# Stage barriers by semaphores alone in a graph convolution and slice attention kernel, without GpSimd's drain

## The diff under test

All nine stage blocks get `no_gpsimd_drain=True`. In three stages whose last GpSimd results nobody on GpSimd waited for, GpSimd now waits for them by semaphore before the stage ends. `give_back` in `cleared_semaphores`, with its `nc.all_engine_barrier()`, is left as it is.

```diff
-        block = ctx.enter_context(nc.Block())
+        block = ctx.enter_context(nc.Block(no_gpsimd_drain=True))
...
@@ transform, GpSimd
             loop(pool, m, group)
+            pool.wait_ge(window_ok, m.nt)
...
@@ first_conv, GpSimd
             steps(pool, m, step)
+            pool.wait_ge(base_ok, m.nt)
...
@@ second_conv, GpSimd
             normalise(m.iters - 1, m.last - 1, SLOTS - 1)
+            pool.wait_ge(weights_ok, m.nt)
```

## What the kernel has to compute

```python
edge_index = jnp.stack([src, dst])
x = x + gnn(_layernorm(x), W1, b1, W2, b2, edge_index)      # two convolutions:
#   gcn(h, W, b) = segment_sum((h @ W)[src] * norm[:, None], dst) + b
#   x1 = gcn(x, W1, b1);  x1 = x1 / max(norm(x1), 1e-12);  result gcn(x1, W2, b2) + x
x = x + ffn(_layernorm(x)[None], ...)[0]
#   weights = softmax((x @ W_x @ W_slice + b) / temperature) over 64 slices, in each head
#   tokens = weighted sums of x @ W_fx;  attention among the tokens;  out = (weights @ mixed) @ W_out + b
```

## Baseline

| | before |
|---|---|
| time, median of 3 runs | 3907.61 us (3903.53 to 3910.19) |
| the profiled execution's own time, and its span | 3901.08 us, 3899.2 us |
| PE busy | 3726.2 us (96%) |
| DVE busy | 3310.3 us (85%) |
| POOL busy | 2391.0 us (61%) |
| ACT busy | 2237.4 us (57%) |
| DMA, mean over the span | 213 GB/s |

### Its profile

One profiled execution on the slowest core, in us unless ns is written; L12 is line 12 of the kernel. 1 busy time (PEld: TensorE's weight loads), 2 busy tenths in 40 slices (PEclk: granted clock), 3 DMA queues, 4 the chain that ended last, 5 costly groups with the idle time before them and its releaser, 6 DMA issues. The chain is left out here.

```text
span 3899.2 us, 101820 instructions
## 1 busy us (share of the span) xinstructions
PE 3726.2 (96%) x21719; PEld 3062.5 (79%) x21720; DVE 3310.3 (85%) x9223; ACT 2237.4 (57%) x7655; POOL 2391.0 (61%) x3169
## 2 busy tenths in 40 slices
PE   3899979999999996999999999999999989999999
PEld 2899968888888884666666666666666679999999
DVE  8999979999999996999999999999999745555555
ACT  0577746666666664666666666666666623333333
POOL 0677767788788865666666666666666423333333
PEclk9999989999999997999999999999999979999999
DMA  1788868888888874444444444444444358887886
GB/s 27 228 262 263 264 211 274 273 275 275 272 275 273 274 248 159 162 163 156 161 157 164 155 163 155 163 161 162 162 161 162 130 200 280 280 280 280 281 279 231
DMA packets 436678, 828.59 MB, mean 213 GB/s; under 512 B 32131, under 2 KB 335491, under 8 KB 411396
## 3 DMA queue, kind: packets, MB, share of 16 engines
q1 hardware_dynamic: 398852, 723.88, 54.8%
q0 software_dynamic: 37632, 102.81, 8.9%
HBM read 465.85 MB, written 360.71 MB: 212 GB/s over the span
## 5 line engine op out<-in xcount | busy, mean ns | idle before, releaser
L1664 PE MATMUL tokens_n<-weights_n,y 128*128 128x512 f32 x1564 | 735.3, 593 | 0.0
L1912 POOL TENSOR_TENSOR o_base<-o_x,b_out 128x256 f32<-128x256 f32 x392 | 276.7, 735 | 477.4 <-DVE o_out L1922 448.6
L1082 PE MATMUL agg_n<-got_n,hot_n 128*128 x2352 | 541.5, 380 | 26.8 <-DMA got_n<-messages,src_now_n 23.0
L1442 POOL TENSOR_TENSOR weights_n<-expd_n,inv_total_n 128x512 f32<-128x512 f32 x392 | 456.7, 1165 | 117.3 <-DVE inv_total_n L1537 117.1
L1903 ACT ACTIVATE o_hi<-o_turned 128x512 fp32r<-128x512 f32 x392 | 234.1, 597 | 501.3 <-PE o_turned L1891 501.3
L1082 PEld LDWEIGHTS agg_n<-got_n,hot_n 128*128 128x128 f32 x2352 | 447.2, 190 | 90.5 <-issue 29.8
L1928 DVE TENSOR_TENSOR o_lo<-o_turned,o_hi 128x512 fp32r<-128x512 f32 x392 | 271.4, 692 | 261.9 <-ACT o_hi L1903 261.9
L1628 PE MATMUL agg_n<-got_hi_n,hot_n 128*128 x1176 | 454.0, 416 | 37.4 <-DVE got_n L1519 37.4
L1403 ACT ACTIVATE expd_n<-logits_n,neg_top_n 128x64 f32<-128x64 f32 x1568 | 463.7, 307 | 0.0
L1425 POOL DMA_INDIRECT got_n<-messages,src_now_n x392 | 401.4, 1024 | 96.3 <-issue 59.1
L974 POOL DMA_INDIRECT got_n<-messages,src_now_n x392 | 408.4, 1042 | 84.2 <-issue 57.3
(11 more groups left out here) (195 smaller groups left out, 10214.1 us busy)
## 6 DMA issues: line engine op xcount, KB each, us to landing
slice_weights<-weights_n SPq DMA_DIRECT2D x98, 1024.0 KB, 4.0
o_weights<-slice_weights SPq DMA_DIRECT2D x98, 1024.0 KB, 5.9
t_rows<-in_x SPq DMA_DIRECT2D x98, 512.0 KB, 4.6
messages<-t_out SPq DMA_DIRECT2D x98, 512.0 KB, 3.2
own_n<-messages SPq DMA_DIRECT2D x98, 512.0 KB
base_n<-in_x SPq DMA_DIRECT2D x98, 512.0 KB, 4.8
messages<-out_n SPq DMA_DIRECT2D x98, 512.0 KB, 3.2
z<-base_n SPq DMA_DIRECT2D x98, 512.0 KB, 3.5
```

The costliest lines, as they stand in the source:

```text
L1082: done = pe.matmul(agg[:, j, :], hot[:, b * SLOTS + j, n, :], got[:, bass.ds(k, 1), :].rearrange("p a d -> p (a d)"), start=n == 0, stop=n ...
L1442: pool.tensor_tensor(heads(weights[:, b, j, :]), heads(expd[:, j % 2, :]), per_head(inv_total[:, j % 2, :]), ALU.mult).then_inc(weights_ok, 1)
L1664: done = pe.matmul(tokens[c][:, :], m.y[0:rows, b % 2, j, c * P:(c + 1) * P], weights[0:rows, b, j, :], start=at == 0, stop=at == last_tile)
```

## Timing with the edit

About level: a run takes 0.35% more time than it did.

| | before | after |
|---|---|---|
| time, median | 3903.78 us (3897.61 to 3910.19, 11 runs) | 3918.25 us (3911.54 to 3923.51, 11 runs) |
| ratio after / before, 95% interval | | 1.0035 (1.0027 to 1.0043) |
| the profiled execution's own time, and its span | 3901.08 us, 3899.2 us | 3917.86 us, 3916.2 us |

The account below looks back on a forecast made before the run. PE, busy 96% of the span, was taken as untouched, with the change acting only at stage ends. Twice 8.1 us exposed less 4.5 us gained gave 11.7 us more, about 3919 us, range 3899 to 3923 us.

Parts of the forecast that it names:

- What bounds the kernel, and where the change acts: Whole kernel: PE is busy 96% of the span, untouched by the change, which acts only at the ends of the stages.
- The gain at the two ends: Ends of both convolutions: the barrier no longer waits for GpSimd's drain, taking 0.6 and 3.9 us away, 4.5 us in all.
- The added waits: GpSimd's new semaphore waits before stage ends: they are for results long due and cost nothing.
- would inherit those 8.1 us: Unchanged barrier at L113: its DRAIN takes over GpSimd's long drain after each convolution, twice 8.1 us exposed, all engines waiting.
- The rival: L113's drain stays at 0.04 us, only 4.5 us go: about 3903 us; chance 0.38 for within 0.2%.

## Review

### Why the prediction gave the right side for the wrong reason

The main cause of the slowdown: the barrier without GpSimd's drain has one instruction more on DVE in each block (the program of one stage), five blocks lie ahead of the second convolution, and so DVE's code there lies 5 instructions later. DVE's queue stands still for about 0.36 us at places fixed in its code, and the first of them in each round of that stage's loop moved from behind the one-hot tensor (`hot_n`) to in front of it. GpSimd's normalisation of the weights then starts 0.13 us ahead of it and holds it up: 22 times, once in each round, it takes 1.33 us and not 0.56 us, and the rounds follow in 66.4 us and not 65.5 us, 19.4 us more over the stage. The number that shows it: five instructions that are never executed, put into DVE's program alone with every barrier as it was, gave 3921.4 us (one run) against 3903.0 us and the same 22 long operations; with two such instructions on DVE none of them was long, with three all 22 were, and the time went from 3912.2 to 3928.7 us. With 251 such instructions more in the changed kernel, so that its code is shifted by 256, it took 3901.8 us and had none. The balance of the two traces: 19.4 us more in that loop, 2.8 us more in the mixing of the tokens (cause open), 3.8 us less at the barrier behind the second convolution, 1.2 us less ahead of it and 0.2 us less behind the mixing, together 17 us.

**What bounds the kernel, and where the change acts.** The prediction held that the work in the stages is untouched and only the ends of the stages change. The instructions that do the work are indeed the same. But each engine's code is one string, and an instruction added anywhere moves all that follows. The prediction put this at nothing, and it was the largest term, 19.4 us. The rows before the change could have hinted at it only as a risk: the one-hot tensor's operation began 0.23 us ahead of GpSimd's operation (2172.76 against 2172.99 us), so the order of the two hung on less than one standstill of 0.36 us.

**The gain at the two ends.** The prediction read that GpSimd's drain ended 0.6 and 3.9 us after SP was ready, and forecast these as gains; measured were 0.5 us (the release 0.2 us behind SP's drain and not 0.7 us) and 3.8 us (0.2 us and not 4.0 us). This reading of the rows was right: the barrier waited for GpSimd's drain, and waits now for SP.

**The added waits.** The waits by semaphore on GpSimd were forecast to cost nothing. At the ends of both convolutions GpSimd was through them and at its branch at 1467.8 and 3133.6 us, and SP, which waits for the last stores, came at 1475.4 and 3137.9 us. Right.

**The step that failed: the barrier behind the clearing of semaphores (L113) "would inherit those 8.1 us" of each of GpSimd's two long drains.** It did not. Its DRAIN took 0.04 to 0.06 us in the changed kernel, all four times. Nor did the DRAIN of the clearing itself (L112), which stands between the two and which the prediction did not mention: 0.13 and 0.12 us behind the convolutions. The inference was drawn from a pattern (8.1 us after the gathers, 0.93 us after the transform, 0.04 us right behind a long drain) as if something had been piling up that the first drain had to clear. The two traces do not bear that out: with the long drain taken out, the next one is as short as before. With a drain put back by hand into the changed kernel at the end of both convolutions, it took 8.07 us again, the rounds of the loop stayed at 66.4 us, and the total was 3913.7 us (one run), not the 3903.0 us of before. So the 8.1 us are the price of that one DRAIN in that place; what makes it so dear there and so cheap at L113 these runs do not show.

**The rival.** The condition that the prediction named for the other side, the drain at L113 staying at 0.04 us, came true, and by its sum the kernel should have been 4.5 us faster, about 3903 us. With the code's place put right by the 251 instructions the changed kernel took 3901.8 us beside 3903.0 us for the kernel before: 1.1 us less, with an interval from 5.9 us less to 2.0 us more, which holds those 4.5 us and also no gain at all. Without the padding it took 3918.25 us. That the forecast of 3919 us lies so near is chance: 16.2 us of inherited drains that did not exist stood in for 19.4 us in the loop and 2.8 us in the mixing of the tokens that were not thought of. The base of the forecast, 3907.6 us from three runs, was also 3.8 us above the median of the eleven.

### What to carry to other kernels

A change that adds or removes even one instruction ahead of a tight loop can move the time by more than the change is worth; here one never executed instruction was worth 16 us of 3912. Before a small gain or loss is put down to what a change does, compare the rounds of the loops that it does not touch, and pad the other kernel with never executed instructions until the code lies alike. Where a DVE operation that reads two SBUF tiles and a GpSimd operation start within a few tenths of a microsecond of each other on the critical path, the thing to try is to fix their order by a semaphore or to put other work between them; no run here tried it.

### What the runs showed of the hardware

- DVE's queue stood still for 0.36 us (behind the 35th instruction of a round 0.45 us from one start to the next, where 0.09 us pass without it) at places 256 instructions apart in its code: behind the 35th and 291st of a round, and behind the 30th and 286th with the code 5 later. With the code 2 or 3 later a third standstill of 0.36 us showed, 128 instructions behind the first, and at the other shifts none.
- After the branch at the end of the second convolution's loop (376 instructions) DVE's queue needed 2.7 to 3.1 us until it went on, in every kernel (2034.6 to 2037.3 us before, for one). In its three shorter loops (83 to 214 instructions) it needed 0.27 to 0.36 us, and the other engines needed 0.16 to 0.33 us in all of theirs. The Trainium skill's page "Runtime: NRT & Kernel Launch", section "Instruction fetch mechanics", says that a taken branch to a target outside the two blocks at hand has to wait until the target is fetched. The trace is in line with that, since by the standstills this loop lies in three blocks; no run here shows the cause by itself.
- A DVE operation with two SBUF inputs and a GpSimd operation hold each other up by the order of their starts: the one-hot tensor's operation took 1.33 us and GpSimd's operation 1.04 us where GpSimd was 0.13 us ahead, 0.56 and 1.23 us where DVE was 0.23 us ahead, and DVE's operation takes 0.51 us as a rule.
- GpSimd's DRAIN at the end of a stage with indirect DMAs took about 8.1 us once its last operation was done (8.07 us where it was put in by hand behind a wait), although the last gathers were tens of us old; the one behind the transform took 0.93 us. The next DRAINs, of the clearing and of the barrier behind it, took 0.07 to 0.26 us and 0.03 to 0.06 us, with or without a long one ahead of them.
